# Causal attention in nine steps of 512 columns instead of twelve of mixed widths, with the value products moved into the middle of a step

## The edit

The 36 blocks of 128 x 128 in the causal triangle are laid out as nine banks of 512 columns, for the maxima and for the exponentials alike. A bank holds one tile or two (`part`): the narrow tiles share. A tile under 256 columns is still computed 256 wide, and the second part overwrites what the first has too much. The number of score matmuls and masks stays as it was; the number of steps, of reductions and of exponentials falls to three quarters, each over a whole bank. For shared banks the maxima are taken for each 128 columns and the smallest of the negated ones is found later. Value products read their columns of a bank (`SUMS`). They are issued after the second of the four rounds instead of after the fourth, and the exponentials run two steps ahead instead of three.

```diff
-PIECES = ((4, 384, 256), (2, 0, 384), (6, 0, 512), (7, 0, 512), (5, 0, 512), (0, 0, 128),
-          (4, 0, 384), (1, 0, 256), (3, 0, 512), (5, 512, 256), (7, 512, 512), (6, 512, 384))
-NP = len(PIECES)
...
+BANKS_S = (
+    (((0, 0, 256, 0, 0), (2, 0, 384, 128, 384)), 3),
+    (((3, 0, 512, 0, 384),), 24),
+    (((4, 0, 512, 0, None),), 8),
+    (((5, 0, 512, 0, None),), 22),
+    (((6, 0, 512, 0, None),), 15),
+    (((7, 0, 512, 0, None),), 28),
+    (((4, 512, 256, 0, 0), (6, 512, 384, 128, 384)), 11),
+    (((1, 0, 256, 0, 128), (5, 512, 256, 256, 384)), 18),
+    (((7, 512, 512, 0, 384),), 29),
+)
+NP = len(BANKS_S)
 PAIRS = MAPS // 2
 UNITS_G = PAIRS * NP
-ORDER = ((0, 3, 1, 2), (0, 6, 1, 2, 7, 3, 4, 5))
-STEPS = tuple((c, j) for c in range(S // HALF) for j in ORDER[c])
...
+STEPS = (
+    ((0, 0, 512, 0, 0),),
+    ((3, 256, 256, 256, 384), (1, 128, 384, 0, 0)),
+    ((2, 256, 256, 0, 0), (6, 768, 256, 256, 256)),
+    ((0, 512, 512, 0, None),),
+    ((1, 512, 512, 0, None),),
+    ((2, 512, 512, 0, None),),
+    ((3, 512, 512, 0, None),),
+    ((4, 512, 512, 0, 0),),
+    ((7, 768, 256, 256, 384), (5, 640, 384, 0, 0)),
+)
 NS = len(STEPS)
-DIAGONAL = tuple(s for s, (c, j) in enumerate(STEPS) if P * j >= HALF * c)
...
+SUMS = (
+    ((0, 0, 0, 512),),
+    ((1, 1, 0, 384), (1, 3, 384, 128)),
+    ((2, 2, 0, 256),),
+    ((3, 0, 0, 512), (2, 6, 256, 256)),
+    ((4, 1, 0, 512),),
+    ((5, 2, 0, 512),),
+    ((6, 3, 0, 512),),
+    ((7, 4, 0, 512),),
+    ((8, 5, 0, 384), (8, 7, 384, 128)),
+)
+FIRST_SUM, LAST_SUM = (0, 3), (2, 8)
+LAST_READ = tuple(max(v for v in range(NS) if any(p[0] == t for p in SUMS[v])) for t in range(NS))
 PROBS = 3
-LAG = 3
+LAG = 2
 SLOTS = 2
 BANKS = 3
-FP32R_LEAST = 256
...
-EARLY = 14
+EARLY = 10
...
-                last = not diagonal_piece(unit_of(n)[1])
-                mm = nc.tensor.matmul(ps_s[:, bank_s + j, 0:width], q, k, start=True, stop=last)
-                if last and j == PAIRS - 1:
+                mm = nc.tensor.matmul(ps_s[:, bank_s + j, to:to + width], q, k, start=True, stop=diagonal is None)
+                if diagonal is None and j == PAIRS - 1:
...
-                if n >= BANKS:
+                if n >= BANKS and part == 0:
                     pe.wait_ge(exped, n - BANKS + 1)
-                mm = nc.tensor.matmul(ps_t[:, n % BANKS, start:HALF], k, q, start=True, stop=s not in DIAGONAL)
-                if s not in DIAGONAL:
+                mm = nc.tensor.matmul(ps_t[:, n % BANKS, to:to + width], k, q, start=True, stop=diagonal is None)
+                if diagonal is None:
                     mm.then_inc(scored_t, 1)
 
...
             def beside(step, e, unit):
 
-                if step:
-                    scores_t(*step, e)
-                if unit:
-                    scores(*unit, e % PAIRS)
-                for a in range(2):
+                for part in range(2):
                     if step:
-                        future_masks(*step, e, a)
+                        scores_t(*step, e, part)
                     if unit:
-                        score_masks(*unit, e % PAIRS, a)
+                        scores(*unit, e % PAIRS, part)
+                    for a in range(2):
+                        if step:
+                            future_masks(*step, e, part, a)
+                        if unit:
+                            score_masks(*unit, e % PAIRS, part, a)
 
             def pv(g, s):
 
                 lay = layer_of(g)
-                c, j = STEPS[s]
-                lo = HALF - columns(s)
                 pe.wait_ge(exped, UNITS_T * g + MAPS * (s + 1))
                 if s == 0:
                     pe.wait_ge(v_ready, g + 1)
-                if j == ORDER[c][0] and 2 * g + c > 0:
-                    pe.wait_ge(out_read, 2 * g + c)
-                for m in range(MAPS):
-                    mm = nc.tensor.matmul(ps_o[32 * m:32 * m + 32, lo:HALF], vst[:, g % 2, m % lay.kmaps, j, :],
-                                          probs[:, s % PROBS, m, lo:HALF],
-                                          start=(j == ORDER[c][0]), stop=(j == ORDER[c][-1]))
+                if s in FIRST_SUM and (g or s):
+                    pe.wait_ge(out_read, 2 * g + FIRST_SUM.index(s))
+                for part, (t, j, lo, width) in enumerate(SUMS[s]):
+                    for m in range(MAPS):
+                        mm = nc.tensor.matmul(ps_o[32 * m:32 * m + 32, HALF - width:HALF],
+                                              vst[:, g % 2, m % lay.kmaps, j, :], probs[:, t % PROBS, m, lo:lo + width],
+                                              start=s in FIRST_SUM and part == 0,
+                                              stop=s in LAST_SUM and part == len(SUMS[s]) - 1)
                 mm.then_inc(summed, 1)
 
             def body(g):
@@ -1056,10 +1089,10 @@
                             if k == NS - 1 and n == PER_STEP - 1 and j == 0:
                                 turn_out(g, 1)
                             beside(step, PAIRS * n + j, unit)
+                        if old and n == 0:
+                            pv(*old)
                     if k == ROWS_STEP and g + 1 < GROUPS:
                         turn_rows(g + 1)
-                    if old:
-                        pv(*old)
                     if k == OUT0_STEP:
                         turn_out(g, 0)
 
@@ -1081,26 +1114,24 @@
         @block.scalar
         def _(act):
             def exp(g, s):
-                lo = HALF - columns(s)
                 if NS * g + s >= PROBS:
-                    act.wait_ge(summed, NS * g + s - PROBS + 1)
+                    g0, t = (g, s - PROBS) if s >= PROBS else (g - 1, s - PROBS + NS)
+                    act.wait_ge(summed, NS * g0 + LAST_READ[t] + 1)
                 for e in range(MAPS):
                     n = UNITS_T * g + MAPS * s + e
-                    m = map_of(e)
                     act.wait_ge(scored_t, n + 1)
-                    nc.scalar.activation(probs[:, s % PROBS, m, lo:HALF], ps_t[:, n % BANKS, lo:HALF],
-                                         ACT.Exp, scale=layer_of(g).scale).then_inc(exped, 1)
+                    nc.scalar.activation(probs[:, s % PROBS, map_of(e)], ps_t[:, n % BANKS], ACT.Exp,
+                                         scale=layer_of(g).scale).then_inc(exped, 1)
 
             def read_out(g, c):
-                last_step = max(s for s in range(NS) if STEPS[s][0] == c)
-                act.wait_ge(summed, NS * g + last_step + 1)
+                act.wait_ge(summed, NS * g + LAST_SUM[c] + 1)
                 nc.scalar.copy(osb[:, c], ps_o[:]).then_inc(out_read, 1)
 
             for s in range(LAG):
                 exp(0, s)
             for g in range(GROUPS):
                 for k in range(NS):
-                    if k == 3:
+                    if k == LAST_SUM[0]:
                         read_out(g, 0)
...
             def maxima(g, n):
-                (h, piece), par = unit_of(n), g % 2
-                r, k0, keys = PIECES[piece]
-                at = r if k0 == 0 else QB + r - QB // 2
+                (h, at), par = unit_of(n), g % 2
+                parts, to = BANKS_S[at]
                 bank = next_bank()
-                nc.vector.tensor_reduce(tops[:, par, PAIRS * h:PAIRS * (h + 1), at], ps_s[:, bank:bank + 2, 0:keys], AX.X, ALU.max,
-                                        negate=True).then_inc(freed, 1)
-            def least_of_pieces(g, count):
+                maps = slice(PAIRS * h, PAIRS * (h + 1))
+                if len(parts) == 1:
+                    nc.vector.tensor_reduce(tops[:, par, maps, to], ps_s[:, bank:bank + 2], AX.X, ALU.max,
+                                            negate=True).then_inc(freed, 1)
+                else:
+                    nc.vector.tensor_reduce(tops[:, par, maps, to:to + SEGMENTS],
+                                            ps_s[:, bank:bank + 2].rearrange("p m (s n) -> p m s n", n=P), AX.X, ALU.max,
+                                            negate=True).then_inc(freed, 1)
+            def least_of_parts(g, count):
 
                 par = g % 2
                 dve.wait_ge(freed, count)
-                nc.vector.tensor_tensor(tops[:, par, :, QB // 2:QB], tops[:, par, :, QB // 2:QB], tops[:, par, :, QB:NP],
+                nc.vector.tensor_reduce(least[:, par, :, 0::2],
+                                        tops[:, par, :, 0:TOPS // 2].rearrange("p m (i s) -> p m i s", s=SEGMENTS), AX.X,
                                         ALU.min).then_inc(tops_min, 1)
+                nc.vector.tensor_reduce(least[:, par].rearrange("p m (a b o) -> p m o b a", a=2, b=2)[:, :, 1],
+                                        tops[:, par, :, TOPS // 2:TOPS].rearrange("p m (b a s) -> p m b a s", b=2, a=2), AX.X,
+                                        ALU.min).then_inc(tops_min, 1)
 
             def high_tops(g):
-                dve.wait_ge(tops_min, g + 1)
```

(108 more changed lines are left out.)

## The program it belongs to

```python
def _L0_attn_ref(hidden_states, wq, wk, wv, wo, lambda_q1, lambda_k1, lambda_q2, lambda_k2):
    ...
    causal = jnp.where(jnp.tril(jnp.ones((S, S), dtype=bool)), 0.0, -1e+30).astype(jnp.float32)
    s1 = jnp.einsum('bhqd,bhkd->bhqk', q1, k1) * scale + causal
    s2 = jnp.einsum('bhqd,bhkd->bhqk', q2, k2) * scale + causal
    a1 = jax.nn.softmax(s1.astype(jnp.float32), axis=-1).astype(q1.dtype)
    a2 = jax.nn.softmax(s2.astype(jnp.float32), axis=-1).astype(q1.dtype)
    ...
    aw = a1 - lam_full * a2
    attn = jnp.einsum('bhqk,bhkd->bhqd', aw, v) * (1.0 - LAMBDA_INIT)
    ...

def _L0_ffn_ref(hidden_states, ln1_w, ln2_w, Wq, Wk, Wv, Wo, A, B, W_in_base, W_up_base, W_down):
    ...
    attn = _attention(x, Wq, Wk, Wv, Wo)          # causal softmax attention, 16 heads of 32
    mod = MOD_SCALE * jnp.tanh(attn @ A)
    h = _rmsnorm(residual, ln2_w)
    gate_pre = h @ W_in_base.T + mod * (h @ A) @ B
    gate = jax.nn.silu(gate_pre)
    up = h @ W_up_base.T
    mlp_out = gate * up @ W_down.T
    return residual + mlp_out

x = L0_attn_hidden_states                          # (2, 1024, 512) float32
xn = _layernorm(x, axis=-1)
x = x + _L0_attn_ref(xn, ...) + _L0_ffn_ref(xn, ...)
```

## Where the time went without the edit

| | |
|---|---|
| time, median of three runs | 2515.46 us (2509.22 to 2517.39) |
| the profiled execution: its time, its span | 2522.76 us, 2520.9 us |
| first layer, 300 us from 1100 us | PE busy 293.33, DVE 227.40, ACT 203.00 us, granted clock 1.00 |
| second layer, 100 us from 1750 us | PE busy 97.50, DVE 52.51, ACT 63.87 us, granted clock 1.00 |
| 1460 to 1560 us, where the second layer begins | PE busy 100.00 us, granted clock 0.50 |
| score matmuls of either kind | 1920 each |
| value products | 3840 instructions, two for each product |
| maxima (TENSOR_REDUCE) | 960, mean 956 ns |
| exponentials | 1920, mean 493 ns |

### Its profile

How to read it: one execution, slowest core, us unless ns; L and a number is a source line. 1 busy time by engine, 2 the same in 40 slices (tenths; PEclk the granted TensorE clock), 3 DMA queues, 4 the chain that set the end, 5 groups by cost and what they waited for, 6 DMA issues and landing times. The chain is left out here.

```text
span 2520.9 us, 43539 instructions
## 1 busy us (share of the span) xinstructions
PE 2325.7 (92%) x16776; PEld 1513.0 (60%) x16776; DVE 1526.2 (61%) x2132; ACT 1105.7 (44%) x2380; POOL 255.2 (10%) x217
## 2 busy tenths in 40 slices
PE   3789785999999999999999999999979799999999
PEld 3677663555555555555555544555547588888887
DVE  4877773677777777777777723666614444444443
ACT  3344330466666666666666622666651111101110
POOL 1543340000000000000000000000000111111111
PEclk9899896699999999999999955999989899999999
DMA  4344437022222333332333520443026100000001
GB/s 164 140 169 166 175 142 121 15 41 42 42 41 42 44 44 44 44 44 44 44 44 44 108 51 18 93 102 67 8 113 241 34 26 26 25 25 25 25 1 67
DMA packets 96591, 173.47 MB, mean 69 GB/s; under 512 B 31674, under 2 KB 44474, under 8 KB 95434
## 3 DMA queue, kind: packets, MB, share of 16 engines
q1 hardware_dynamic: 96420, 171.10, 28.2%
HBM read 108.17 MB, written 60.85 MB: 67 GB/s over the span
## 5 line engine op out<-in xcount | busy, mean ns | idle before, releaser
L1128 DVE TENSOR_REDUCE att_neg_tops<-att_scores 128x2 f32<-128x1024 f32 (+1 forms) x960 | 892.5, 956 | 446.0 <-PE att_scores L969 303.7
L1091 ACT ACTIVATE att_probs<-att_scores_t 128x512 f32<-128x512 f32 (+3 forms) x1920 | 845.4, 493 | 552.4 <-PE att_scores_t L1018 384.2
L1005 PE MATMUL att_scores_t<-att_q_stack,att_k_stack 50*128 50x512 f32 (+5 forms) x1920 | 768.2, 441 | 5.8 <-ACT att_probs L1091 1.4
L957 PE MATMUL att_scores<-att_k_stack,att_q_stack 48*128 48x512 f32 (+5 forms) x1920 | 727.8, 427 | 34.2 <-DMA att_future_halves<-att_future_b 26.1
L1005 PEld LDWEIGHTS att_scores_t<-att_q_stack,att_k_stack 50*128 50x128 f32 (+1 forms) x1920 | 348.4, 192 | 368.3 <-ACT att_probs L1091 256.8
L1045 PE MATMUL att_out<-att_probs,att_v_stack 128*32 128x512 f32 (+3 forms) x3840 | 422.8, 514 | 0.0
L957 PEld LDWEIGHTS att_scores<-att_k_stack,att_q_stack 48*128 48x128 f32 (+1 forms) x1920 | 348.3, 195 | 89.5 <-DVE att_neg_tops L1128 33.8
L1593 PE MATMUL ps_gate_up<-ht_all,win 128*128 128x512 f32 x1536 | 365.7, 391 | 15.9 <-DVE win L1669 15.9
L1593 PEld LDWEIGHTS ps_gate_up<-ht_all,win 128*128 128x128 f32 x1536 | 289.7, 189 | 76.6 <-issue 16.3
L1018 PE MATMUL att_scores_t<-att_future_halves,att_ident_halves 64*128 64x128 bf16 x2048 | 286.8, 226 | 0.0
L969 PE MATMUL att_scores<-att_mask_halves,att_ident_halves 64*128 64x128 bf16 x2048 | 279.9, 228 | 0.0
(11 more groups left out here) (132 smaller groups left out, 1800.5 us busy)
## 6 DMA issues: line engine op xcount, KB each, us to landing
q_parts<-q_parts SPq DMA_DIRECT2D x48, 512.0 KB, 2.7
att_q_stack<-q_parts SPq DMA_DIRECT2D x192, 128.0 KB
k_parts<-q_parts SPq DMA_DIRECT2D x24, 512.0 KB, 3.0
att_k_stack<-k_parts SPq DMA_DIRECT2D x192, 64.0 KB
att_q_stack<-q_parts SPq DMA_DIRECT2D x24, 512.0 KB
att_k_stack<-k_parts SPq DMA_DIRECT2D x24, 512.0 KB
h_parts<-ht SPq DMA_DIRECT2D x16, 512.0 KB, 3.3
ht_all<-h_parts SPq DMA_DIRECT2D x2, 4096.0 KB, 24.2
```

The lines of the kernel that those rows point to most:

```text
L957: mm = nc.tensor.matmul(ps_s[:, bank_s + j, 0:width], q, k, start=True, stop=last)
L1005: mm = nc.tensor.matmul(ps_t[:, n % BANKS, start:HALF], k, q, start=True, stop=s not in DIAGONAL)
L1091: nc.scalar.activation(probs[:, s % PROBS, m, lo:HALF], ps_t[:, n % BANKS, lo:HALF], ACT.Exp, scale=layer_of(g).scale).then_inc(exped, 1)
L1128: nc.vector.tensor_reduce(tops[:, par, PAIRS * h:PAIRS * (h + 1), at], ps_s[:, bank:bank + 2, 0:keys], AX.X, ALU.max, negate=True).then_in ...
```

## Measured

The kernel now needs 5.9% more time.

| | before | after |
|---|---|---|
| time, median | 2516.43 us | 2668.78 us |
| all runs | 2509.22 to 2524.67 us | 2667.01 to 2702.25 us, and a fifth of 2657.38 us |
| ratio | 1 | 1.0591 (1.0549 to 1.0634) |
| profiled span | 2520.9 us | 2700.4 us |

The profiled execution of after took 2702.25 us, at a mean clock over its span of 0.882, and the other four runs of this kernel 2657.38 to 2670.39 us, at 0.893 to 0.900; what the trace shows of groups and waits is read from it, the time from the median.

A forecast was written before the change was run, and what follows sets the result against it. TensorE was taken to set the pace. First layer: net +0.8 us x 32 groups = +26 us; second: -1.6 us x 8 = -13 us; sum +13 us, giving 2528 us, 8 in 10 between 2465 and 2575.

The forecast's parts named there:

- That TensorE sets the pace: Where the change acts, TensorE was taken to set the pace: 32.2 us a first-layer group, about 38 us a second-layer one.
- That the clock stays as it was: Unstated in the prediction: its terms are columns, fixed costs and waits, with none for a change of TensorE's clock.
- strongest way to the other side: The array overlaps added parts with loads and the next round, hardly paying the fixed 0.20: 2 us less a group, 2450 us.
- the copy of the sums: The 0.59 us copy now stands just before products that need the bank: a new cost of about 0.4 us a group.
- narrow masked tiles against wide ones cost 2.4 us more a group: First-layer rounds: fifteen masked parts on the longer side of nine steps, against one matmul in each of twelve: 3 x 4 x 0.20.
- the forecast's own price of columns: In the first layer's rounds of score matmuls, 0.21 us per 512 columns, beside a fixed 0.20 us.
- 0.2 for columns: First layer, longer side of the rounds: 512 more columns a group, costing 0.2 us.
- three turns from the rounds to the products fewer (nine steps for twelve) save 0.9 us: Three fewer turns to the value products a group, each about 0.3 us beyond its columns: 0.9 us saved.
- products in the middle of a step cover the wait of its fourth round for an exponential and save 1.3 us: Value products now cover the fourth round's wait for an exponential, 0.13 us in ten of twelve steps: 1.3 us saved.
- Second layer: Matmuls fill 98 rows, nothing ran side by side, so the 2.4 does not arise: -1.6 us a group, x 8 = -13 us.

The follow-up runs named there:

- shared banks face to face: Kernel with one step's products behind the turn, only the maxima's nine banks reordered so shared banks meet shared steps of the exponentials: 2509.6 us, 0.9960 of before.

## Looking back

### Why the prediction was wrong

**The main cause.** The change takes the value products (the matmuls into `att_out`) away from behind the turn of the maxima's rows, a transpose that TensorE does once a group of four score maps. There they had given VectorE 1.00 us to empty a slot, the piece of PSUM that the next score matmul writes. Now TensorE waits 0.66 us at that place once a group, and behind the wait its granted clock falls from 1.00 to 0.50 (2.4 to 1.2 GHz) in most groups. In the 29 groups of the first layer the clock was at half for 306 us, which cost 133 of the 170 us by which they grew in the profiled execution. Four numbers show it: with the products of that one step alone put back behind the turn the kernel takes 2523.8 us in place of 2668.8; with the products last in all nine steps it takes 2487.0 us; with only that one step's products in the middle, and all others last, 2739.0 us and a clock of 0.80; and with the wait filled by five needless transposes, nothing else moved, 2596.8 us, with 96 us at half clock. The falls that are left start behind a second, shorter wait (0.37 us at the turn of the sums) that the move of the products brought as well.

The Trainium skill's page "TensorE: Matmul & The Clock Gate" tells, under "A second HAM failure mode: psum-queue depth-cycling", of an engine that idles briefly between groups of matmuls as it cycles through PSUM banks, and whose clock swings between the two levels. The trace agrees: what is waited for is a slot in PSUM, 0.66 us long. The same page of the Trainium skill tells, under "HAM oscillation — how this bites in real kernels", of a clock that falls behind waits for DMA of 3 to 5 us; here far shorter ones did it, and the measurement decides.

**That TensorE sets the pace: right.** VectorE and ScalarE lost a quarter of their instructions and it brought nothing by itself.

**That the clock stays as it was: this is the step that failed.** The sum that gave 2528 us never had it as a term. It was made of columns, fixed costs and waits at the full clock, the range (2465 to 2575 us) held nothing else, and even the strongest way to the other side was a matter of overlap. The profile before had a warning: the mean clock was 1.00 through the first layer and 0.50 for over 100 us where the second began. Of the new waits it named one, for the copy of the sums (0.4 us a group). The wait for a slot behind the turn, 0.66 us, it did not have, nor what the clock does behind a wait.

**That narrow masked tiles against wide ones cost 2.4 us more a group on the longer half of the array: right in kind, too large, and the total came out otherwise.** The forecast took 0.20 us for each masked part that nine shared steps add to the longer half. When the shared banks were set face to face, which takes as many parts off again, the rounds of score matmuls in a group went from 20.9 to 19.1 us, without the waits. So a part costs 0.15 us with its columns (1.8 / 12), and about 0.12 without them, an estimate by the forecast's own price of columns. The group itself became only 0.65 to 0.94 us shorter, as TensorE then waited 1.0 us more for VectorE and ScalarE. And yet nine steps with the products last need 31.65 us a group and the twelve needed 32.10; their rounds took 20.9 and 20.8 us without the waits, where the forecast had counted 2.6 us more (2.4 for the parts, 0.2 for columns). Something that the forecast left out gives the cost of the parts back. A likely candidate, not shown by a run of its own, is the waits of the weight loads for exponentials: 13.7 us in two groups before, 6.0 us with nine steps and the products last.

**That three turns from the rounds to the products fewer (nine steps for twelve) save 0.9 us: less.** In one group each, all the products took 9.4 us in twelve steps and 9.0 us in nine, 0.4 us saved.

**That products in the middle of a step cover the wait of its fourth round for an exponential and save 1.3 us: wrong, even in sign.** In the twelve-step kernel this move alone made a group 0.71 us longer at full clock and the whole 0.8% slower (2537.1 us). The weight loads waited for exponentials as before (14.2 us in two groups for 13.7). The move put 0.38 us of waits for the copy of the sums (0.4 had been forecast) and 0.32 us of waits for a slot in each group, and took one of 0.50 us away; the rest of the 0.71 us lies in the rounds, and its cause is open. In the nine-step kernel the move costs 33.38 - 31.65 = 1.73 us, of which 1.16 hang on the step with the turn.

**Second layer: wrong.** There 1.6 us less a group were forecast and 1.04 us more were measured at full clock, with the same move of the products; with the products last a group takes 37.47 us for 38.00.

Not settled: what else than the wait decides on a fall. A wait of 1.14 us with the products right behind it brought eleven short falls (38 us at half clock in all); 0.65 us with score matmuls behind it brought one in every group (470 us); the kernel before waited up to 0.64 us, ahead of a turn with products behind, and had none. That dense work right behind the wait guards the clock fits these three, but no run kept a wait's length and changed only what follows it. Nor is it known why in the changed kernel the same wait of 0.66 us, with the same work behind it, brought a fall in 16 of 29 groups and none in the others.

### What to carry to other kernels

Long matmuls of another kind (here the value products) are also what lets the other engines catch up: before they are moved, list each wait that they cover, by slot and by who frees it, above all at the odd places of a loop that come once a group. Then ask of each new wait on TensorE where it lies and what follows it, since at half clock the next microseconds count double: a wait of under 1 us cost over 4 us a group here. And take a change apart: the nine banks with the products last were 1.4% faster than before, hidden under a move that cost 7%.

### What the runs showed of the hardware that was not expected

- A wait of TensorE of 0.65 us once a group was enough to bring its granted clock down in every group (groups of 39.4 us with it and 31.65 us without). In the changed kernel the clock stayed at half for 3 to 41 us after a fall; in the fall of 41 us at 542 us PE is busy 1.00 in every slice of 1 us.
- More work made the kernel faster: five more transposes a group, in the place of a wait, took 72 us off.
- The length of a wait does not order the damage: waits of 1.14 us in one kernel went with 38 us at half clock, waits of 0.65 us in another with 470 us.
- TensorE's work became 2 us a group shorter and the group only 0.65 to 0.94 us (shared banks face to face): what the other engines did not keep up with came back as 1.0 us of waits.
- At the change of layer the clock is at half for 84 to 123 us in all in each of the kernels run, before and after alike, although TensorE's records show no idle time ahead of it (PE busy 1.00 in each of the six slices of 1 us before the fall in the kernel before). Nothing here explains it.
